# The output projections of the second chunk's tiles, moved ahead of the first transposes

## What was changed

TensorE issues the projections of tiles 4 to 7 directly after those of tiles 0 to 3 and before the first transposes, and no longer between the GELU steps of chunk 0. VectorE takes the moments of tile 4 ahead of the first chunk's normalization and those of tiles 5 to 7 right after it, before it copies out the first U1 product. Chunks 1 and 2 keep their order.

```diff
@@ TensorE
             tensor.wait_ge(s_ave, 4 * NP)
-            for j in range(4):
+            for j in range(8):
                 project_out(j)
             for j in range(4):
                 transpose2(j)
...
-                    if c < 3 and fc % 4 == 2 and fc < 16:
+                    if 1 <= c < 3 and fc % 4 == 2 and fc < 16:
                         project_out(4 * c + 4 + fc // 4)
@@ VectorE
             for j in range(4):
                 moments2(j)
+            moments2(4)
             normalize2(0)
+            for j in range(5, 8):
+                moments2(j)
             for c in range(4):
...
                 if c < 3:
-                    for j in range(4 * c + 4, 4 * c + 8):
-                        moments2(j)
+                    if c:
+                        for j in range(4 * c + 4, 4 * c + 8):
+                            moments2(j)
                     normalize2(c + 1)
```

## The program it belongs to

```python
x = x + _L0_attn_ref(_layernorm(x), W_attn, W_proj)     # polymax(q k^T) v, then y @ W_proj
x = x + _L0_ffn_ref(_layernorm(x), U1, V1, b1, U2, V2, b2)
# _L0_ffn_ref:
    P = jnp.einsum('bsd,dr->bsr', x, U1)                # 1024 -> 256
    H = jax.nn.gelu(jnp.einsum('bsr,rf->bsf', P, V1) + b1)   # 256 -> 4096
    Q = jnp.einsum('bsf,fr->bsr', H, U2)                # 4096 -> 256
    return jnp.einsum('bsr,rd->bsd', Q, V2) + b2        # 256 -> 1024
```

## The kernel as it stood

| what | value |
|---|---|
| median of 3 runs | 1170.74 us |
| the profiled execution's own time | 1170.25 us |
| its span on the slowest core | 1168.7 us |
| TensorE (PE) busy | 971.4 us, 83% |
| VectorE (DVE) busy | 917.9 us, 79% |
| ScalarE (ACT) busy | 783.5 us, 67% |
| GpSimd (POOL) busy | 301.4 us, 26% |

### Profiler output for the unedited kernel

One profiled execution on the slowest core, in us unless ns is written; L12 is line 12 of the kernel. 1 busy time (PEld: TensorE's weight loads), 2 busy tenths in 40 slices (PEclk: granted clock), 3 DMA queues, 4 the chain that ended last, 5 costly groups with the idle time before them and its releaser, 6 DMA issues.

```text
span 1168.7 us, 24185 instructions; the slowest of 8 cores (1165.1 to 1168.7 us)
## 1 busy us (share of the span) xinstructions
PE 971.4 (83%) x8288; PEld 502.7 (43%) x8288; DVE 917.9 (79%) x929; ACT 783.5 (67%) x960; POOL 301.4 (26%) x208
## 2 busy tenths in 40 slices
PE   1778998998999899899889999966687597978777
PEld 1655554554554455455455445522122243433333
DVE  4985999999999999999999999999985333334422
ACT  2665887888788788888888878874572234352444
POOL 1005025113412503501431231357600303030300
PEclk9998998999899899999999989985557799989999
DMA  8762200200200100020000000037801100404011
GB/s 251 239 199 56 55 2 1 56 2 2 55 2 2 28 29 2 2 56 2 2 2 2 2 1 2 1 106 231 249 10 37 36 18 1 144 1 126 1 72 73
DMA packets 42628, 63.00 MB, mean 54 GB/s; under 512 B 2064, under 2 KB 31888, under 8 KB 42512
## 3 DMA queue, kind: packets, MB, share of 16 engines
q1 hardware_dynamic: 42512, 61.46, 17.3%
HBM read 53.07 MB, written 8.39 MB: 53 GB/s over the span
## 4 chain that ended last, share of the span: by engine, by line
PE 58%; DVE 17%; issue 12%; ACT 7%; POOL 2%; SPq 1%; DMA 1%; DVEq 0%; ACTq 0%; POOLq 0%
PE ps L308 36%; PE ps L309 20%; DVE pool_e L722 8%; ACT pool_e L571 4%; POOL msum L629 2%; DVE stats L676 2%; PE ps L347 1%; ACT pool_e L602 1%; PE ps L464 1%; DVE pool_e L687 1%; DVE pool_kt L659 1%; SPq L266 1%; ACT pool_e L573 1%; DVE pool_e L717 1%; DVE pool_e L715 1%
## 5 line engine op out<-in xcount | busy, mean ns | idle before, releaser
L722 DVE SCALAR_TENSOR_TENSOR pool_e<-pool_e 128x1024 bf16<-128x1024 bf16 x512 | 638.6, 1295 | 13.0 <-ACT pool_e L571 6.8
L571 ACT ACTIVATE pool_e<-ps 128x1024 bf16<-128x1024 f32 x544 | 530.3, 1027 | 160.6 <-PE ps L309 140.9
L308 PE MATMUL ps<-pool_w,pool_l 128*128 128x256 bf16 (+1 forms) x2112 | 279.1, 283 | 6.3 <-DVE pool_kt L659 5.1
L309 PE MATMUL ps<-pool_e,pool_kv 128*64 128x512 bf16 (+3 forms) x1472 | 221.2, 361 | 74.5 <-DVE pool_e L722 59.7
L629 POOL TENSOR_TENSOR msum<-msum 128x65 f32<-128x65 f32 x120 | 140.3, 1169 | 483.9 <-DVE msum L664 470.0
L308 PEld LDWEIGHTS ps<-pool_w,pool_l 128*128 128x128 bf16 x2112 | 196.2, 99 | 84.4 <-issue 55.3
L309 PE MATMUL ps<-pool_q,pool_kt 64*128 64x512 bf16 (+3 forms) x1472 | 190.5, 352 | 15.3 <-ACT pool_e L573 7.9
L309 PEld LDWEIGHTS ps<-pool_e,pool_kv 128*64 128x64 bf16 x1472 | 76.0, 112 | 194.0 <-issue 189.8
L308 PE MATMUL ps<-pool_e,pool_l 128*128 128x512 bf16 x512 | 122.9, 388 | 33.2 <-ACT pool_e L602 25.9
L602 ACT ACTIVATE pool_e<-ps,b_sb 128x512 bf16<-128x512 f32 x128 | 84.0, 689 | 82.5 <-PE ps L308 82.4
L309 PEld LDWEIGHTS ps<-pool_q,pool_kt 64*128 64x128 bf16 x1472 | 58.0, 97 | 117.2 <-issue 112.5
(11 more groups left out here) (58 smaller groups left out, 702.8 us busy)
## 6 DMA issues: line engine op xcount, KB each, us to landing
pool_av<-x_nat SPq DMA_DIRECT2D x16, 1024.0 KB, 6.1
pool_w<-W_attn SPq DMA_DIRECT2D x24, 512.0 KB, 8.1
pool_kv<-x_nat SPq DMA_DIRECT2D x16, 512.0 KB, 7.5
pool_w<-U SPq DMA_DIRECT2D x10, 512.0 KB, 4.8
pool_w<-V SPq DMA_DIRECT2D x10, 512.0 KB, 4.9
pool_w<-W_proj SPq DMA_DIRECT2D x8, 512.0 KB, 5.0
y<-pool_kt SPq DMA_DIRECT2D x8, 512.0 KB, 3.5
y<-pool_kv SPq DMA_DIRECT2D x8, 512.0 KB, 3.5
```

The costliest lines, as they stand in the source:

```text
L308: return tensor.matmul(o, l, r, skip_group_check=True, start=st, stop=sp)
L309: return tensor.matmul(o, l, r, skip_group_check=True, start=st, stop=sp, tile_position=tp)
L571: j = scalar.activation(eb[N % 4], S, AF.Relu)
L722: vector.scalar_tensor_tensor(g, e, G_LIN, e, ALU.add, ALU.mult).then_inc(s_g, 1)
```

## Measured

Change in run time: +0.44%.

The changed kernel took 1175.61 us (median of 8 runs) against 1170.52 us (median of 8 runs); the ratio is 1.0044, 95% interval 1.0033 to 1.0055, so it is slower by 0.44%. Three of the changed kernel's runs stood at 1201.51 to 1269.95 us with one die at a lower clock; no ratio here counts such runs, and the median of the other five is 1174.50 us. The profiled execution took 1173.91 us, its span on the slowest core 1172.3 us.

What follows compares the result with a forecast made beforehand. TensorE sets the pace, alternating with VectorE between the last attention tile and first GELU. +20.8 - 13.8 - 2.0 = +5.0 us, perhaps +1 us for the clock, partly returned: 1176.0 us, range 1172.8 to 1178.6; slower: 83%.

Steps and rivals of the forecast that it cites:

- The head: From the fourth projection to the first transposes: four more projections with their waits start the transposes 20.8 us later.
- The normalization between the adds: On VectorE in the head: first normalizations end near 923.4, so the sixth projection's add comes only near 924.7.
- Chunk 0: GELU steps of chunk 0: gives back 13.8 us for four projections and about 2 us of a wait.
- The wait: TensorE's 4.70 us behind the second chunk's logarithm: some 2.7 us stay, about 2 us come back.
- The clock in the head: Seventh projection may start at the low clock: perhaps +1 us, partly returned by a first transpose at the higher clock.
- The forecast's way to no loss: Transposes and U1 product ahead of chunk 0: clock stays high, 5.1 us together, ending near 1170.7 us; not expected.
- The sum: Head and chunk 0 together: +20.8 - 13.8 - 2.0 = +5.0 us.

## Afterwards

### Why the prediction was right

The main cause: the four projections were moved from a place where TensorE ran them back to back to one where each had to wait until VectorE had emptied the only pair of PSUM banks, the accumulators that TensorE writes. Only the first of them found idle time there; the other three, with their waits, put off the transposes. The head (the stretch from the projections up to the first V1 product) became 20.82 us longer, chunk 0 behind it only 17.46 us shorter; with a second pair of banks the same move made the kernel faster. The forecast said 1176.0 us (1172.8 to 1178.6) and slower; 1175.61 us was measured, 0.44% slower (0.33% to 0.55%). Step by step:

- **The head.** The forecast let the first transposes start 20.8 us later: one projection in the idle gap, then three that each wait for the add before, one of these adds standing behind the first normalizations. Measured from the fourth projection's start, the transposes came 21.95 us later. The fifth, sixth and eighth projection held TensorE for 3.61 us each and waited 1.54 us; the seventh waited 6.21 us, as the add ahead of it started at 923.81 us, right behind 7.01 us of normalizing. That it is the banks was shown by alternating the first eight projections between two pairs: the kernel fell to 1161.61 us, and in the kernel before the same edit of its first four projections alone gave 1165.02 us, so with two pairs the move gains 3.4 us (3.2 us by the ratios), where with one it loses 5.1 us (0.44% of 1170.52 us). In both kernels with the move the transposes stand behind all eight projections in TensorE's program; whether taking them ahead of the last ones would have avoided the loss with one pair of banks was not tried. The Trainium skill, page "Perfetto Trace Analysis", section "Matmuls", says that independent groups of matmuls should rotate through different PSUM banks so that the eviction of one overlaps the next; these two runs agree, and the seven projections that ran unbroken for 26.08 us show it.
- **The normalization between the adds.** It looks like the culprit in the trace, being behind the longest wait, but it is the smaller part. With all moments taken first, the 6.21 us wait fell to 1.54 us, a wait of 4.03 us for the normalization appeared ahead of the transposes, and of the 3.4 us that the change costs from the second projection to chunk 0's first V2 product 1.5 us came back. The kernel took 1172.64 us, still 0.27% slower than before (1169.64 us).
- **Chunk 0.** The forecast took back 13.8 us for the four projections and 2.0 us of TensorE's wait behind the second chunk's logarithm on ScalarE, 15.8 us in all. Chunk 0 gave back 17.46 us. The projections stood at 3.45 us each as said. The wait is the term that was mis-sized: it fell by 2.40 us, from 4.70 to 2.30 us, and the matmuls and transposes behind it became 1.25 us shorter (24.63 us from the end of the wait to the first V2 product before, 23.38 us after), as the clock was no longer low there. The first four matmuls behind the wait took 1.87 us at a granted clock of 0.50 before, and 1.02 us at 1.00 after.
- **The clock in the head.** The forecast added perhaps 1 us for a seventh projection at the low clock, with part of it returned. The projection took 5.28 instead of 3.61 us, 1.67 us more, at a mean granted clock of 0.68 instead of 1.00; the first two groups of transposes took 0.61 instead of 1.01 us, and the U1 product 6.22 instead of 6.54 us. From the first transposes to the first V1 product that gave 1.13 us back. The forecast's way to no loss was a clock that stays high through all transposes and the U1 product, for 5.1 us. Its 0.45 us for a group of transposes is the distance between starts; the duration at the high clock is 0.61 us, so the way was worth about 4.5 us. It came in by about a quarter: the third group of transposes was already at 1.01 us, at a granted clock of 0.50, as the forecast had expected.
- **The sum.** In the head and chunk 0 the change cost 3.36 us on the slowest core and 3.5 us in the median of all, while the forecast had 5.0 us from those terms. The kernel became 5.1 us slower by the ratio (3.9 to 6.4 us by its interval). From 1170.52 to 1174.50 us, the median that leaves the three longest runs out, it is 4.0 us; from 1169.64 us, the median of 17 runs of the kernel before in the experiments, 4.9 us; and the profiled pair of executions lie 3.66 us apart. The hit to 0.4 us is therefore closer than its terms were, and in part luck. By the ratio's interval some 0.4 to 3 us of the measured loss don't lie in this stretch, nor behind it (177.96 us before, 177.55 us after). Ahead of it the cores differ among themselves: the first projection started at 883.78 to 887.53 us before and at 881.76 to 888.15 us after, with medians of 885.8 and 885.6 us. In the profiled pair nothing is left to explain: the span of the slowest core grew by 3.6 us, of which 0.6 us lie ahead of the first projection, 3.4 us between it and the first V2 product, and -0.4 us behind. Why the runs taken together give up to 1.4 us more stays open.

That one projection costs next to nothing in the gap was shown by moving tile 4's alone, with its add and moments behind the first normalization: the transposes then started 8.61 us after the fourth projection's start, against 8.47 us before, and the kernel took 1166.20 us against 1169.64 us. The gain by the ratio is 0.23%, barely clear of noise (interval 0.01% to 0.45%).

### What to carry to other kernels

Before moving work into a gap, count how much of it fits there and what every further piece waits for: here 4.86 us held one projection of 3.61 us, and each later one cost at least 5.16 us where it went, for 3.45 us where it came from. When the pieces pass through one accumulator, give them a second before bringing more of them together: with two pairs of banks the same move turned from a loss of 5.1 us into a gain of 3.2 us. And the longest wait in a trace isn't its price: taking away the 6.21 us wait, and the low clock behind it, moved the transposes forward by only 2.1 us, since the next dependency stood close behind it.

### What the runs showed of the hardware

- TensorE's clock went and came back between neighbouring groups (changed kernel, slowest core). After 1.54 us waits between projections of 3.61 us it stayed at 1.00, the 2.4 GHz level. After the 6.21 us wait a projection took 5.28 us: it began at 0.50, the 1.2 GHz level, and its mean granted clock was 0.68. Of four groups of eight transposes right behind a projection, with waits of 1.26 us between them, the first two took 0.61 us at 1.00 and the next two 1.01 us at 0.50.
- The same wait need not have the same effect. The wait of 2.30 us behind the logarithm that stands in chunk 0 left the clock high in the changed kernel (four matmuls in 1.02 us, the transposes behind them in 0.61 us), but on core 3 of the kernel that took all moments first the same matmuls took 1.25 us and the transposes 1.06 us behind a wait of the same 2.30 us, and on seven of its eight cores chunk 0 took 0.7 us longer than in the changed kernel. What makes the difference was not tried.
- With two pairs of banks, VectorE's reading of one pair while TensorE filled the other cost neither anything that the rows show: the add stayed at 1.22 us, and seven projections ran back to back (112 matmuls in 26.08 us).

The rows of the second point, core 3 of the kernel with all moments first:

```profile
966.79 1.25 PE L308 MATMUL ps<-pool_e,pool_l 128*128 128x512 bf16 x4 [2.30 <-ACT pool_e L602]
967.84 1.06 PE L464 MATMUL ps<-ident_sb,pool_q 128*128 128x128 bf16 x8
```
